# A normalising stage with channels on partitions: centring and variance by matmuls, in an attention and convolution kernel

**Profile.** The page is one execution under the profiler, slowest core; times in us unless marked ns, Lnnn a source line. Parts: engine busy times, 40 slices in busy tenths (PEclk is TensorE's granted clock), DMA queues, the critical chain, the costliest instruction groups (busy, mean ns, idle before and its releaser), DMA issues. The chain is left out here.

```text
span 3792.7 us, 100190 instructions
## 1 busy us (share of the span) xinstructions
PE 2936.9 (77%) x28695; PEld 2557.8 (67%) x28695; DVE 2563.5 (68%) x8195; ACT 2191.5 (58%) x5951; POOL 1844.4 (49%) x1899
## 2 busy tenths in 40 slices
PE   0266767999999999999999999307989898935565
PEld 0266666777777777777777777206989898934554
DVE  6899996888888888888888888485545454412222
ACT  0133333888888888888888888303555555522222
POOL 0377773444444444444444444226656665303444
PEclk9999999999999999999999999758999999968899
DMA  7344442333333333333333333328484848356654
GB/s 291 142 149 146 141 138 78 71 76 77 77 77 76 77 76 77 77 77 77 76 76 76 77 76 78 100 55 151 123 158 134 167 134 159 95 218 247 247 191 183
DMA packets 660342, 457.27 MB, mean 121 GB/s; under 512 B 312231, under 2 KB 591034, under 8 KB 652843
## 3 DMA queue, kind: packets, MB, share of 16 engines
q1 hardware_dynamic: 644062, 354.44, 36.9%
q10 hardware_dynamic: 16128, 100.67, 6.9%
HBM read 271.28 MB, written 170.15 MB: 116 GB/s over the span
## 5 line engine op out<-in xcount | busy, mean ns | idle before, releaser
L843 ACT ACTIVATE at_p<-at_p,at_top 128x256 f32<-128x256 f32 x2048 | 1018.3, 499 | 257.1 <-DVE at_top L756 226.5
L756 DVE CUSTOM_DVE_ANT_0 at_p<-at_s,nbias 128x256 f32<-128x256 f32 x2048 | 751.4, 414 | 276.4 <-issue 147.7
L1193 PE MATMUL cv_cp<-cv_tk,cv_xc 128*128 128x96 f16 (+1 forms) x4608 | 691.5, 259 | 114.9 <-issue 55.5
L1193 PEld LDWEIGHTS cv_cp<-cv_tk,cv_xc 128*128 128x128 f16 x4608 | 549.4, 157 | 117.9 <-issue 110.0
L1193 PE MATMUL cv_cp<-cv_tk,cv_xl 128*128 128x36 f16 (+1 forms) x4608 | 622.5, 220 | 5.1 <-issue 5.1
L886 POOL TENSOR_TENSOR at_rb<-at_rec,half 128x256 f32<-128x256 f32 x256 | 158.4, 619 | 895.4 <-DVE at_rec L771 895.4
L1193 PEld LDWEIGHTS cv_cp<-cv_tk,cv_xl 128*128 128x128 f16 x4608 | 564.9, 154 | 9.2 <-issue 6.3
L676 PE MATMUL at_ptp<-ident,at_p 128*128 128x128 f32 x4096 | 531.5, 273 | 1.9 <-ACT at_pt L851 1.3
L676 PEld LDWEIGHTS at_ptp<-ident,at_p 128*128 128x128 f32 x4096 | 470.7, 141 | 29.4 <-ACT at_p L843 2.6
L1169 POOL TENSOR_TENSOR cv_raw<-cv_raw,mean 128x1024 f32<-128x1024 f32 x80 | 244.6, 3058 | 356.9 <-DMA cv_raw<-x_halo 356.9
L843 ACT ACTIVATION_READ_ACCUMULATOR at_p<-at_p,at_top 128x1 f32 x2048 | 385.7, 188 | 0.0
(11 more groups left out here) (148 smaller groups left out, 6253.0 us busy)
## 6 DMA issues: line engine op xcount, KB each, us to landing
cv_raw<-x_halo SPq DMA_DIRECT2D x80, 512.0 KB, 6.1
st_x<-in_x_dram SPq DMA_DIRECT2D x8, 4096.0 KB, 12.2
no_x<-in_x_dram SPq DMA_DIRECT2D x512, 64.0 KB
zn_transposed<-no_z ACTq DMA_DIRECT2D x64, 512.0 KB, 3.2
at_znt<-zn_transposed SPq DMA_DIRECT2D x256, 128.0 KB, 2.2
at_x<-in_x_dram SPq DMA_DIRECT2D x512, 64.0 KB
x_rows<-at_x SPq DMA_DIRECT2D x512, 64.0 KB
x_halo<-at_x SPq DMA_DIRECT2D x512, 64.0 KB
```

The source lines that it names most:

```text
L756: last = dve.tensor_tensor_reduce(out=probs[u % 2][:, h, j, :], in0=s_ps[h][:, j, :], in1=b["nbias"][:, j, h, :], scale=1.0, scalar=3.0e38 ...
L843: last = act.activation(row, row, ACT.Exp, scale=-1.0, bias=top[u % 2][:, j, h:h + 1], accum_out=tot[u % 2][:, j, h:h + 1])
L1193: last = nc.tensor.matmul(to, blocks, taps, start=last is None, stop=(high == 1 and arow == 2 and side == 1))
```

**Starting point.**

| what | value |
|---|---|
| time, median of 3 runs | 3792.74 us |
| the profiled execution's own time | 3794.79 us |
| its span | 3792.7 us |
| TensorE, VectorE, ScalarE, GpSimd busy | 77%, 68%, 58%, 49% of the span |
| granted TensorE clock in the normalising stage | 1.00 of full speed |
| busy from 200 to 600 us, in the normalising stage (400 us) | TensorE 279.31, VectorE 369.37, ScalarE 151.72, GpSimd 291.36 us |
| attention: one transpose of 128x128 f32 on TensorE (L676) | 273 ns |
| attention: one matmul of 256 f32 columns on TensorE (L629, 1000 to 1400 us) | 380 ns |
| attention: one ScalarE pass over 128x512 f32 out of PSUM (L851) | 578 ns |

**Reference program.**

```python
def _gn(v, G=32, eps=1e-5):              # one mean and variance for each group of 4 channels
    ...
    return ((g - m) / jnp.sqrt(s + eps)).reshape(v.shape)

def _L0_conv_ref(z, single_mask, ln_gamma, ln_beta, Wq, Wk, Wv, Wb, Wg, Wout):
    def _layer_norm(x, gamma, beta):
        mu = jnp.mean(x, axis=-1, keepdims=True)
        var = jnp.var(x, axis=-1, keepdims=True)
        return (x - mu) * jax.lax.rsqrt(var + EPS) * gamma + beta
    zn = _layer_norm(z, ln_gamma, ln_beta)
    ...
    bias = jnp.transpose(zn @ Wb, (0, 3, 1, 2))                       # 4 heads
    bias = bias + NEG * (~single_mask)[:, None, None, :]
    scores = jnp.einsum('bijhc,bikhc->bihjk', q, k) / np.sqrt(C) + bias[:, None]
    ...                                                               # softmax, gate, output projection

x = x + _L0_conv_ref(_gn(x), ...)
x = x + _L1_conv_ref(_gn(x), ...)                                     # 7x7 gated convolution
```

**Patch.** The stage works with channels on partitions from the start. A step is two image rows: four tiles of 128 tokens are transposed by TensorE as they were loaded; ScalarE applies the group norm's scale and shift, which now are one number per partition; a matmul with the identity minus 1/128 takes off the mean over the channels; ScalarE squares; a matmul with 1/128 everywhere gives the variance, on every partition; ScalarE takes the root, VectorE the reciprocal over all 512 columns, and multiplies with the centred values and gamma; GpSimd adds beta. The bias heads are computed once in four steps, by four matmuls on column tiles of 32, are copied out, stored to a scratch tensor `bias` in DRAM and, after the last step, read back in `nbias`'s layout with 16 transfers. The stage of statistics makes the per-partition scale and shift by two more matmuls; the set-up makes the centring matrix and the negated bias weights.

```diff
@@ setup_stage, GpSimd
+            ch.link(pool.tensor_scalar(b["centre"][:, :], b["ident"][:, :], -1.0 / C, None, ALU.add))
+            pool.wait_ge(w_in, 16 * 11)
+            ch.link(pool.tensor_scalar(b["wbn"][:, 0:HEADS], b["wb"][:, :], -1.0, None, ALU.mult))
@@ stats_stage
+            dve.tensor_copy(by_c[:, :, :, :], me[:, :, :].unsqueeze(3).to_broadcast([P, 2, G, GC])).then_inc(me_ready, 1)
...
+            for a in range(2):
+                last = nc.tensor.matmul(pc[:, a:a + 1], by_c[:, a].rearrange("p g c -> p (g c)"), b["mean_w"][:, 0:1],
+                                        start=True, stop=True)
...
+            ch.link(dve.tensor_copy(b["gn_col"][:, 0:1], rs[:, 0, G:G + 1]))
+            ch.link(dve.tensor_scalar(b["gn_col"][:, 1:2], rs[:, 1, G:G + 1], -1.0, None, ALU.mult))
@@ norm_stage (its old body, as printed above, goes)
-    RQ = 4
...
+    RP = 2
+    T = RP * WT
+    W = T * P
+    NS = N // RP
+    RING = 8
+    YC = 4
+    GROUP = 4
     xv = [d["x"][0].rearrange("r (b t m) c -> t r m b c", t=WT, m=BW // WT)[t] for t in range(WT)]
...
         xt = [sb(f"no_x{s}", [P, T, C]) for s in range(RING)]
+        zt = [sb(f"no_z{s}", [P, W]) for s in range(RING)]
+        y = [sb(f"no_y{s}", [P, W]) for s in range(2)]
+        sq = [sb(f"no_sq{s}", [P, W]) for s in range(2)]
+        rstd = [sb(f"no_r{s}", [P, W]) for s in range(2)]
+        std = [sb(f"no_std{s}", [P, W]) for s in range(2)]
+        eps = sb("no_eps", [P, 1])
+        bs = [sb(f"no_bs{s}", [P, W]) for s in range(2)]
...
+        zp = [pb(f"no_zp{k}", [P, W]) for k in range(2)]
+        yc = [pb(f"no_yc{k}", [P, W]) for k in range(YC)]
+        vp, bp = pb("no_vp", [P, W]), pb("no_bp", [P, W])
         loaded = [sem(f"no_loaded{s}") for s in range(RING)]
+        stored = [sem(f"no_stored{s}") for s in range(RING)]
+        bias_out = [sem(f"no_biasout{s}") for s in range(2)]
+        t_done, y_ready, c_done, sq_ready, v_done, r_ready, z_made, z_ready = (
+            sem(f"no_{x}") for x in ("t", "y", "c", "sq", "v", "r", "zm", "z"))
+        b_done, b_read, bias_in, neg_ready = sem("no_b"), sem("no_bread"), sem("no_biasin"), sem("no_neg")
+        std_ready, eps_ready = sem("no_std"), sem("no_eps")
+        sp_passed, pool_passed = sem("no_spp"), sem("no_poolp")
         block = ctx.enter_context(nc.Block())
+        def rows(eng, step):
+            lead = 2 * RING
+            turns = (NS - RING - lead) // RING
+            for i in range(lead):
+                step(i, i, 0)
+            with eng.Fori(0, turns) as m:
+                for u in range(RING):
+                    step(m * RING + (lead + u), lead + u, m)
+            for i in range(lead + turns * RING, NS + RING):
+                step(i, i, 0)
+        def group(u, m):
+            return m * (RING // GROUP) + u // GROUP
+        def within(i, u, back):
+            return u >= back and (not isinstance(i, int) or i - back < NS)
         @block.sync
         def _(sp):
+            def load(i, u):
+                for t in range(T):
+                    of = xv[t % WT]
+                    of = of[i * RP + t // WT] if isinstance(i, int) else of[ds(i * RP + t // WT, 1)].squeeze(0)
+                    sp.dma_start(xt[u % RING][:, t, :], of).then_inc(loaded[u % RING], 16)
+            def store(i, u):
+                hold(sp, z_ready, i + 1, sp_passed)
+                sp.dma_start(d["znt"][:, ds(i * W, W)], zt[u % RING][:, :]).then_inc(stored[u % RING], 16)
+            def store_bias(i, u, m):
+                s = u // GROUP % 2
+                hold(sp, b_read, group(u, m) + 1, sp_passed)
+                for g in range(GROUP):
+                    sp.dma_start(d["bias"][:, ds((i - (GROUP - 1) + g) * W, W)], bs[s][g * 32:g * 32 + HEADS, :])\
+                        .then_inc(bias_out[s], 16)
+            for i in range(RING):
+                load(i, i)
+            def step(i, u, m):
+                if not isinstance(i, int) or i + RING < NS:
+                    hold(sp, t_done, i + 1, sp_passed)
+                    load(i + RING, u + RING)
+                if within(i, u, 3):
+                    store(i - 3, u - 3)
+                if within(i, u, 7) and (u - 7) % GROUP == GROUP - 1:
+                    store_bias(i - 7, u - 7, m)
+            rows(sp, step)
             for s in range(RING):
+                sp.wait_ge(stored[s], NS // RING * 16)
+            for s in range(2):
+                sp.wait_ge(bias_out[s], NS // GROUP // 2 * (GROUP * 16))
+            of = d["bias"].rearrange("h (b t m k) -> t m b h k", t=WT, m=BW // WT, k=N)
+            for j in range(WT):
+                for m in range(BW // WT):
+                    sp.dma_start(b["nbias"][m * WB:(m + 1) * WB, j, :, :], of[j, m]).then_inc(bias_in, 16)
+        @block.tensor
+        def _(pe):
+            def transposes(i, u):
+                pe.wait_ge(loaded[u % RING], (i + (RING - u % RING)) * (T * 16 // RING))
+                if u >= 2:
+                    pe.wait_ge(y_ready, i - 1)
                 for t in range(T):
+                    last = nc.tensor.transpose(zp[u % 2][:, t * P:(t + 1) * P], xt[u % RING][:, t, :], b["ident"][:, :])
+                last.then_inc(t_done, 1)
+            def centre(i, u):
+                pe.wait_ge(y_ready, i + 1)
+                if u >= YC:
+                    pe.wait_ge(z_made, i - (YC - 1))
+                nc.tensor.matmul(yc[u % YC][:, :], b["centre"][:, :], y[u % 2][:, :], start=True, stop=True).then_inc(c_done, 1)
+            def variance(i, u):
+                pe.wait_ge(sq_ready, i + 1)
+                if u >= 1:
+                    pe.wait_ge(std_ready, i)
+                nc.tensor.matmul(vp[:, :], b["mean_w"][:, :], sq[u % 2][:, :], start=True, stop=True).then_inc(v_done, 1)
+            def bias(i, u, m):
+                pe.wait_ge(z_ready, i + 1)
+                if u >= GROUP:
+                    pe.wait_ge(b_read, group(u, m))
+                for g in range(GROUP):
+                    last = nc.tensor.matmul(bp[g * 32:(g + 1) * 32, :], b["wbn"][:, :], zt[(u - (GROUP - 1) + g) % RING][:, :],
+                                            start=True, stop=True, tile_position=(0, g * 32))
+                last.then_inc(b_done, 1)
+            def step(i, u, m):
+                if within(i, u, 0):
+                    transposes(i, u)
+                if within(i, u, 1):
+                    centre(i - 1, u - 1)
+                if within(i, u, 2):
+                    variance(i - 2, u - 2)
+                if within(i, u, 5) and (u - 5) % GROUP == GROUP - 1:
+                    bias(i - 5, u - 5, m)
+            rows(pe, step)
+        @block.scalar
+        def _(act):
+            def affine(i, u):
+                act.wait_ge(t_done, i + 1)
+                if u >= 2:
+                    act.wait_ge(c_done, i - 1)
+                act.activation(y[u % 2][:, :], zp[u % 2][:, :], ACT.Identity, bias=b["gn_col"][:, 1:2], scale=b["gn_col"][:, 0:1])\
+                    .then_inc(y_ready, 1)
+            def square(i, u):
+                act.wait_ge(c_done, i + 1)
+                if u >= 2:
+                    act.wait_ge(v_done, i - 1)
+                act.activation(sq[u % 2][:, :], yc[u % YC][:, :], ACT.Square).then_inc(sq_ready, 1)
+            def copy_bias(u, m):
+                s = u // GROUP % 2
+                act.wait_ge(b_done, group(u, m) + 1)
+                if u >= 2 * GROUP:
+                    act.wait_ge(bias_out[s], m * (RING // GROUP // 2 * GROUP * 16) + u // (2 * GROUP) * (GROUP * 16))
+                act.activation(bs[s][:, :], bp[:, :], ACT.Copy).then_inc(b_read, 1)
+            def deviation(i, u):
+                act.wait_ge(v_done, i + 1)
+                if u >= 2:
+                    act.wait_ge(r_ready, i - 1)
+                act.activation(std[u % 2][:, :], vp[:, :], ACT.Sqrt, bias=eps[:, 0:1]).then_inc(std_ready, 1)
+            act.wait_ge(eps_ready, 1)
+            def step(i, u, m):
+                if within(i, u, 0):
+                    affine(i, u)
+                if within(i, u, 2):
+                    deviation(i - 2, u - 2)
+                if within(i, u, 1):
+                    square(i - 1, u - 1)
+                if within(i, u, 6) and (u - 6) % GROUP == GROUP - 1:
+                    copy_bias(u - 6, m)
+            rows(act, step)
         @block.vector
         def _(dve):
+            def reciprocal_std(i, u):
+                dve.wait_ge(std_ready, i + 1)
+                dve.reciprocal(rstd[u % 2][:, :], std[u % 2][:, :]).then_inc(r_ready, 1)
+            def normalise(i, u, m):
+                if u >= RING:
+                    dve.wait_ge(stored[u % RING], (i - u % RING) * (16 // RING))
+                    if u % GROUP == 0:
+                        dve.wait_ge(b_done, group(u, m) - 1)
+                dve.wait_ge(r_ready, i + 1)
+                dve.scalar_tensor_tensor(zt[u % RING][:, :], yc[u % YC][:, :], b["gamma"][:, 0:1], rstd[u % 2][:, :],
```

(155 more changed lines are left out.)

**After the run.** New time over old: 1.0228, so slower.

The kernel takes 3878.94 us after the change (median of 4 runs, 3877.74 to 3881.26) against 3790.32 us for the kernel before in the same comparison (4 runs): a ratio of 1.0228 with a 95% interval of 1.0205 to 1.0252. It is 89 us slower. The profiled execution spans 3875.9 us against 3792.7.

A forecast was written before the change was run, and what follows sets the result against it. VectorE was to bound the normalising stage: 9 us filling, 128 x 4.15 = 531 us and 20 us tail, ending at 701 us against 637, 64 us more. Predicted 3855 us, 3805 to 3905, with chance 0.84 for slower.

The forecast's parts named there:

- The reciprocal's price: VectorE, normalising stage: a reciprocal of 128x512 takes 166 + 510 x 6.2 = 3.3 us in each step.
- The multiplication: VectorE, behind the reciprocal: about 0.65 us, by half of the 1186 ns for 1024 elements.
- The step of 4.1 us: Normalising stage, two image rows: VectorE's reciprocal and multiplication with a semaphore between, against 3.7 us before.
- The filling (9 us): Start of the normalising stage, from about 141 us: 9 us ahead of the 128 steps.
- the tail (20 us): End of the normalising stage: 20 us for the last bias store, its reload by 16 transfers and the mask.
- The step that failed: SyncE's queue, normalising stage: near VectorE's pace, four transfers issued in 3.21 us, five to six a step.
- the sum: Normalising stage: start at about 141 us, 9 us filling, 128 x 4.15 = 531 us, 20 us tail, end at 701 us.
- The way to a faster time: VectorE's reciprocal streams at about 1 ns an element, steps take 3.3 us, kernel about 3750 us; chance of faster 0.10.
- The way to a still slower one: ScalarE: 1.28 us table load at each square/root change, two a step, 4.5 us bound, about 3900 us; no separate chance.
- 64 us later: End of the normalising stage: 701 us against 637, less a little in the drain.

**Why the prediction was right on the sign and 24 us short.**

The main cause of the measured 89 us: a step of two image rows went from 3.72 to 4.40 us on the engine that normalises. The new arithmetic on VectorE, a reciprocal over all 512 columns (3.34 us) and a multiplication (0.75 us), allows no less than 4.11 us, which makes 526 us of the loop against 476 before, 50 us. SyncE's issue queue, which the change gave the stores beside the loads, needs 4.67 us a step in the mean of its loop and added 37 us more. With all stores issued from ScalarE, or the bias stores alone, the 37 us were gone (3838 and 3839 us); with the reciprocal replaced by a copy, and the stores left, nearly nothing was won (3874 us); with both the kernel took 3737 us, 57 us less than before the change.

- The reciprocal's price was right. It was worked out from a reciprocal of 2 elements a partition (166 ns) and one of 32 (353 ns) as 3.3 us for 512, and measured 3343 ns. The Trainium skill, "VectorE: DVE Perf Modes", section "First, the fixed hardware budget", says that a reciprocal runs as an iterated divide; it gives no time per element. That the reciprocal took 3343 ns where a copy of the same 128x512 took 427 ns agrees with it, without showing the divide.
- The multiplication was put at 0.65 us from half of a 1024-element addition and measured 0.75 us. The step of 4.1 us came out as 4.11 us where nothing else held VectorE back.
- The filling (9 us) and the tail (20 us) were right: VectorE began at 148.8 us where 150 was forecast, and 19.0 us lay between its last multiplication and attention's first issue.
- The step that failed is the queue, which the forecast called near VectorE's pace ("SyncE's queue is near it"). Five to six transfers a step at about 0.8 us had been set beside VectorE's 4.1 us, and the sum went on with 4.15 us. Of 128 steps that is 531 us; 563 were measured. The sum gave the queue no term of its own. The issue times were no larger than assumed (0.78 us a load, 0.35 a store, 0.33 a bias store), but each group has a gap of 0.26 to 0.44 us before it, the bias stores come on top in every fourth step, and the mean step of the queue's loop is 4.67 us, 0.56 more than VectorE's. Over 103 steps that is 58 us; 37 of them were seen in VectorE's loop; the other 21, by difference, were hidden by what had been loaded ahead. The shortfall stays hidden only as long as the lead lasts: VectorE waited 0.2 us for the root from 300 to 400 us and 12.4 us from 400 to 500.
- The way to a faster time (a long row streaming at 1 ns an element) did not come about. The way to a still slower one (a table load at each change between square and root) did not either: the passes for root and square follow each other with no table load between, from 148 to 712 us.
- The stage was forecast to end 64 us later and ended 94.0 later, 30 us short; the total is only 24 us short, by luck, for some 11 us came back behind the stage in the profiles, 5 by the medians, which the forecast had not put a number to. The convolution took 829 us in the one profile of the kernel before and 811 to 821 in those of the kernel after and its four variants. Whether that belongs to the change or to the one profile of before was not tried and stays open.
- What neither the forecast nor the experiments took up: the queue is slow only in its loop. In the 16 steps ahead of it, whose addresses are fixed when the program is built, four loads took 2.56 us instead of 3.11, a step with one store 3.18 and one with bias stores 4.58 (186.47 to 191.05 us), 3.53 in the mean of three and one. At that pace the queue would stay ahead of VectorE's 4.11 with all its stores; no run tried it.

**What to carry to other kernels.**

Price the queue that issues transfers like an engine: count its issues a step with their gaps, take the mean over all steps, those with extra issues and those at which the loop turns among them, and compare it with the busiest engine; a ring of buffers hides a shortfall for as many steps as its lead lasts, so the first two hundred microseconds of the stage look fine here. Read the issue times from a loop if the new code issues in a loop: here they were a third longer in the mean than in the steps ahead of it. Removing the busiest engine's work says nothing while a second resource stands at the same pace: here taking either away alone gave 41 and 5 us, and both together 142. A reciprocal over a whole tile, where each token's number stands on all 128 partitions, costs 6.5 ns a column on VectorE (3343 ns for 512); the kernel before had one number per token on its own partition, and took the power of 1024 of them, as 128x8, in 1.67 us on GpSimd, where the new one needs two reciprocals of 3.34 us for as many tokens.

**What the runs showed of the hardware.**

- Moving stores to another engine's queue paid, with the DMA engines 0.34 to 0.40 of their time busy. The Trainium skill, "DMA: Bandwidth & Descriptors", section "Issuing engines are not separate DMA queues", says that issuing from several engines saves only the sequencer's time, "which is usually small relative to the DMA itself". For a single transfer that agrees: a row store took 0.35 us to issue and 2.1 us to land (medians). But issues of one queue follow each other, and here their sum paced the stage: 41 us of the kernel (3878.94 against 3838.03).
- Loads with 128 rows of 512 bytes (64 KB) hold the queue 0.78 us each, the store of 128 rows of 2 KB (256 KB) 0.35 us: neither the bytes nor the number of rows set the time. Which property of a load makes it longer, no run shows.
- The same four loads took 2.56 us in steps with fixed addresses and 3.11 us in the loop of the same queue.
- TensorE's granted clock fell after TensorE had begun to wait for x. In the kernel after it is 1.00 up to 350 us and 0.85 to 0.90 in the mean from 350 to 550, a mix of the levels 2.4 and 1.2 GHz, and TensorE waits up to 4.8 us at a time for x. In the variant with all stores on ScalarE's queue it is 1.00 in the same stretches, where TensorE does not wait for x. The busy share is 65 to 69% in both, but it holds 212 and 208 matmuls at the lower clock against 242 and 246, since each takes longer. No run shows that the clock cost anything here: the queue's steps from 310.97 to 316.77 us, at a clock of 1.00, take as long as those late in the loop (684.30 to 690.11).
